# Gated block with block-quantized MLP: load order, engine orders, warm-up, and the inverse of the quantization step

**Trace summary.** One profiled execution on the slowest core, in us unless ns is written; L12 is line 12 of the kernel. 1 busy time (PEld: TensorE's weight loads), 2 busy tenths in 40 slices (PEclk: granted clock), 3 DMA queues, 4 the chain that ended last, 5 costly groups with the idle time before them and its releaser, 6 DMA issues.

```text
span 130.9 us, 2000 instructions; the slowest of 8 cores (128.7 to 130.9 us)
## 1 busy us (share of the span) xinstructions
PE 119.2 (91%) x746; PEld 75.8 (58%) x746; DVE 105.5 (81%) x178; ACT 84.3 (64%) x116; POOL 22.4 (17%) x44
## 2 busy tenths in 40 slices
PE   4980799999999999998999999989999999999990
PEld 4980588488498848364667676834444444444430
DVE  1631993275889999999999949799999999999982
ACT  4503414996977998498999999959999900700000
POOL 2400343004022004857400000000000000630000
PEclk9999559999999999999999999999999999999997
DMA  3989999999999986039499300000000000299135
GB/s 137 141 299 319 295 334 328 333 335 338 363 325 337 281 168 249 0 71 198 113 270 249 71 0 0 0 5 0 0 0 0 0 0 0 26 133 151 20 125 196
DMA packets 6686, 20.33 MB, mean 155 GB/s; under 512 B 788, under 2 KB 788, under 8 KB 5780
## 3 DMA queue, kind: packets, MB, share of 16 engines
q1 hardware_dynamic: 5040, 17.05, 41.3%
q0 software_dynamic: 1632, 3.15, 15.0%
q10 hardware_dynamic: 4, 0.00, 0.0%
HBM read 14.95 MB, written 3.15 MB: 138 GB/s over the span
## 4 chain that ended last, share of the span: by engine, by line
PE 66%; ACT 16%; DMA 7%; issue 3%; DVE 2%; POOL 2%; SPq 1%; DVEq 1%; ACTq 0%; POOLq 0%
PE ps_h L368 13%; PE ps_o L411 11%; PE ps_h L397 10%; PE ps_o L379 8%; DMA fc_raw<-w_fc_dram 7%; PE ps_t L397 5%; PE ps_h L411 5%; PE ps_t L411 5%; PE ps_t L355 4%; ACT hid L567 4%; ACT habs L583 3%; ACT fcT L540 2%; ACT fcT L590 2%; PE ps_t L341 2%; ACT x2n L560 2%
## 5 line engine op out<-in xcount | busy, mean ns | idle before, releaser
L397 PE MATMUL ps_h<-xqT,fcT 128*128 128x512 bf16 x96 | 23.0, 379 | 1.1 <-ACT xqT L540 0.8
L368 PE MATMUL ps_h<-norm,ctx 128*128 128x256 f32 x64 | 17.5, 437 | 4.6 <-ACT norm L540 4.6
L926 DVE TENSOR_TENSOR hq<-hid,hinv 128x1024 int16<-128x1024 f32 (+2 forms) x13 | 19.0, 1464 | 0.1
L368 PEld LDWEIGHTS ps_h<-norm,ctx 128*128 128x128 f32 x64 | 14.0, 224 | 7.2 <-ACT norm L540 4.8
L583 ACT ACTIVATE habs<-hid 128x1024 bf16<-128x1024 bf16 x16 | 16.8, 1066 | 0.8 <-ACT hid L567 0.4
L567 ACT ACTIVATE hid<-ps_h,fc_bias 128x512 f32<-128x512 f32 x24 | 16.1, 697 | 1.5 <-PE ps_h L397 1.5
L355 PE MATMUL ps_t<-eye,fc_raw 128*128 128x128 f32 x64 | 15.2, 280 | 0.6 <-ACT fcT L540 0.5
L397 PEld LDWEIGHTS ps_h<-xqT,fcT 128*128 128x128 bf16 x96 | 8.9, 98 | 10.9 <-issue 1.2
L379 PE MATMUL ps_o<-ctx,act 128*128 128x512 f32 x32 | 14.7, 597 | 0.0
L411 PE MATMUL ps_o<-projT,hq 128*128 128x512 bf16 x64 | 14.1, 379 | 0.0
L356 PE MATMUL ps_t<-eye,fcmagic 128*128 128x128 bf16 x64 | 14.0, 219 | 0.0
(11 more groups left out here) (87 smaller groups left out, 217.2 us busy)
## 6 DMA issues: line engine op xcount, KB each, us to landing
fc_raw<-w_fc_dram SPq DMA_DIRECT2D x3, 1024.0 KB, 23.9
x<-x_dram SPq DMA_DIRECT2D x8, 256.0 KB, 9.0
ctx<-cols_dram SPq DMA_DIRECT2D x4, 512.0 KB, 15.4
ctx<-rows_dram SPq DMA_DIRECT2D x4, 512.0 KB, 19.6
proj_front<-w_proj_dram SPq DMA_DIRECT2D x2, 1024.0 KB, 20.0
proj_tail<-w_proj_dram SPq DMA_DIRECT2D x2, 1024.0 KB, 26.9
x<-y_bias POOLq DMA_DIRECT2D x2, 1024.0 KB, 9.0
out_dram<-x SPq DMA_DIRECT2D x8, 256.0 KB, 2.1
```

The source lines that it names most:

```text
L368: mm = pe.matmul(ps_h[:, b % RING, c * S:(c + 1) * S], cols[:, b, k, c * P:(c + 1) * P], xnT[:, b % RING, k, :], start=(k == 0), stop=(k = ...
L397: mm = pe.matmul(hidden_bank(g, t), fcT[:, k, t * P:(t + 1) * P], xqT[:, k, TOK * g:TOK * (g + 1)], start=(k == 0), stop=(k == KT - 1))
L926: nc.vector.tensor_tensor(hq[g][:, at, tok].bitcast(I16), hid[g][:, at, tok], hinv[:, tok].unsqueeze(1).broadcast_to([P, end - t, tok.stop ...
```

**Timings so far.**

| | before |
|---|---|
| median of 3 runs | 133.34 us (132.44 to 133.5) |
| time of the profiled execution | 132.68 us |
| its span, slowest core (all cores) | 130.9 us (128.7 to 130.9) |
| granted TensorE clock, slowest core, over the span | 0.968 |
| granted TensorE clock, the other seven | 0.985 to 0.987 |
| TensorE, VectorE, ScalarE, GpSimd busy | 91%, 81%, 64%, 17% |
| idle time of TensorE ahead of the first stage's score matmuls | 4.6 us |
| HBM read | 14.95 MB |
| VectorE, one step of the scale chain, 128x512 | 0.29 us |

**Task.**

```python
def block_quant(v, m_bits, bk):                       # 3 bits, blocks of 32 along the last dimension
    vb = v.reshape(*lead, K // bk, bk)
    amax = jnp.max(jnp.abs(vb), axis=-1, keepdims=True)
    e = jnp.floor(jnp.log2(jnp.maximum(amax, tiny)))
    scale = jnp.exp2(e - m_bits)
    q = jnp.round(vb / scale) * scale
...
def _L0_ffn_ref(x, w_fc, b_fc, w_proj, b_proj):
    h = block_quant(x) @ block_quant(w_fc).T + b_fc    # 512 -> 2048
    h = jax.nn.gelu(h, approximate=False)
    return block_quant(h) @ block_quant(w_proj).T + b_proj   # 2048 -> 512
# x, ctx: (32, 256, 512) float32
h = jnp.einsum('eth,efh->etf', layernorm(x), ctx)      # scores, 256 x 256 for each batch
x = x + tanh(g_xattn) * jnp.einsum('etf,efh->eth', gelu_tanh(h), ctx)   # mix
x = x + tanh(g_ffn) * _L0_ffn_ref(layernorm(x), w_fc, b_fc, w_proj, b_proj)
```

**Patch.** All loads are issued in another order: the first batch's columns come third, the fc weights later. TensorE's, ScalarE's and VectorE's programs are reordered throughout. ScalarE begins with the copies of "xn" 0 and 1 instead of the magnitudes of the first fc chunk. The warm-up matmuls ahead of the first scores go from 8 to 20. The inverse of a quantization step, which took three VectorE instructions from the largest magnitude (mask, step, inverse), takes two (mask and flip, then bounded add), and the step itself is made from the inverse on GpSimd, in parallel with the first multiplication by the inverse. The projection's scales are changed in the same way.

```diff
-WARM = (20, 36, 8)
+WARM = (20, 36, 8, 20)
...
-STEP_TO_INVERSE = 254 << 7
-
-
-TURNS = ([("xn", 0), ("xn", 1), ("fc", 0), ("fc", 1)] + [("xn", n) for n in range(2, 7)]
-         + [("fc", 2), ("xn", 7), ("xq", 0), ("fc", 3)] + [("xq", n) for n in range(1, 4)]
-         + [("fc", n) for n in range(4, 16)] + [("xq", n) for n in range(4, 8)])
+INVERSE_TO_STEP = 254 << 7
+GREATEST = 251 << 7
+
+
+TURNS = ([("xn", n) for n in range(0, 7)] + [("fc", 0), ("fc", 1), ("xn", 7)] + [("xq", n) for n in range(0, 3)]
+         + [("fc", 2), ("fc", 3), ("xq", 3)] + [("fc", n) for n in range(4, 16)] + [("xq", n) for n in range(4, 8)])
 TURN = {step: n for n, step in enumerate(TURNS)}
...
             load_x(0)
             load_x(1)
+            load_cols(0)
+            load_x(3)
             load_x(2)
-            load_cols(0)
+            load_x(7)
+            load_rows(0)
+            load_x(5)
+            load_x(4)
+            load_cols(1)
+            load_x(6)
             load_fc(0)
-            load_x(3)
-            load_x(4)
-            load_x(5)
-            load_fc(1)
-            load_rows(0)
-            load_x(6)
-            load_x(7)
-            load_fc(2)
-            load_cols(1)
-            load_cols(2)
             load_rows(1)
             load_proj(0)
+            load_cols(3)
+            load_cols(2)
+            load_fc(1)
             load_proj(1)
-            load_cols(3)
             load_rows(2)
+            load_fc(2)
+            load_proj(2)
             load_fc(3)
-            load_proj(2)
             load_proj(3)
             load_rows(3)
+            load_fc(4)
             load_biases()
-            load_fc(4)
...
+            def step(out, inverses, done):
+
+                nc.gpsimd.tensor_scalar(out.bitcast(I16), inverses.bitcast(I16), -1.0, float(INVERSE_TO_STEP),
+                                        ALU.mult, ALU.add).then_inc(done, 1)
+
+            def proj_step(half):
+                at = slice(2 * DC * half, 2 * DC * (half + 1))
+                pool.wait_ge(pinv_done, half + 1)
+                step(pstep[:, at], pinv[:, at], pstep_done)
+
+            def hidden_step(g):
+                pool.wait_ge(hinv_done, g + 1)
+                if g > 0:
+                    pool.wait_ge(hq_ready, ROUNDS_BEFORE[g])
+                step(hstep[:], hinv[:], hstep_done)
...
+            proj_step(0)
+            proj_step(1)
             norm2(3)
+            hidden_step(0)
             add_bias(1)
+            hidden_step(1)
...
             turn("xn", 0)
             warm(WARM[2])
             turn("xn", 1)
-            warm(WARM[2])
+            warm(WARM[3])
             scores(0)
+            mix(0)
+            turn("xn", 2)
+            turn("xn", 3)
+            mix(1)
+            scores(1)
+            turn("xn", 4)
+            turn("xn", 5)
+            mix(2)
+            mix(3)
+            turn("xn", 6)
             turn("fc", 0)
             turn("fc", 1)
-            turn("xn", 2)
-            mix(0)
-            turn("xn", 3)
-            mix(1)
-            turn("xn", 4)
-            turn("xn", 5)
-            scores(1)
-            turn("xn", 6)
-            turn("fc", 2)
-            mix(2)
-            mix(3)
+            scores(2)
             turn("xn", 7)
             turn("xq", 0)
-            scores(2)
+            turn("xq", 1)
             scores(3)
+            turn("xq", 2)
+            mix(4)
+            turn("fc", 2)
             turn("fc", 3)
-            mix(4)
+            turn("xq", 3)
             mix(5)
-            turn("xq", 1)
-            turn("xq", 2)
-            turn("xq", 3)
+            fc(0, 0)
+            turn("fc", 4)
+            turn("fc", 5)
             mix(6)
             mix(7)
-            fc(0, 0)
+            turn("fc", 6)
             fc(0, 1)
-            turn("fc", 4)
-            turn("fc", 5)
+            turn("fc", 7)
...
-            magnitudes_fc(0)
             copy("xn", 0)
             copy("xn", 1)
-            magnitudes_fc(1)
             gelu1(0)
-            copy("fc", 0)
-            copy("fc", 1)
-            norm1(2)
             copy("xn", 2)
             copy("xn", 3)
-            magnitudes_fc(2)
+            norm1(2)
+            magnitudes_fc(0)
+            gelu1(1)
             norm1(3)
             copy("xn", 4)
+            norm2(0)
             copy("xn", 5)
-            gelu1(1)
-            norm2(0)
             copy("xn", 6)
-            copy("fc", 2)
             magnitudes_proj(0)
+            copy("fc", 0)
+            magnitudes_fc(1)
+            copy("fc", 1)
+            norm2(1)
             copy("xn", 7)
             magnitudes_proj(1)
-            norm2(1)
+            copy("xq", 0)
+            copy("xq", 1)
             gelu1(2)
-            copy("xq", 0)
+            magnitudes_fc(2)
+            gelu1(3)
+            copy("xq", 2)
+            magnitudes_proj(2)
+            copy("fc", 2)
+            load_gelu()
+            copy("fc", 3)
+            copy("xq", 3)
             magnitudes_fc(3)
-            gelu1(3)
-            copy("fc", 3)
-            load_gelu()
-            magnitudes_proj(2)
-            copy("xq", 1)
             magnitudes_proj(3)
-            copy("xq", 2)
-            copy("xq", 3)
+            copy("fc", 4)
+            copy("fc", 5)
             norm2(2)
             magnitudes_fc(4)
...
-            def step(out, powers, done):
-                nc.vector.tensor_scalar(out, powers, TINY, 2.0 ** -MBITS, ALU.max, ALU.mult).then_inc(done, 1)
-
-            def inverse(out, steps, done):
-
-                nc.vector.tensor_scalar(out.bitcast(I16), steps.bitcast(I16), -1.0, float(STEP_TO_INVERSE),
-                                        ALU.mult, ALU.add).then_inc(done, 1)
+            def turned_exponents(out, values, done):
+
+                nc.vector.tensor_scalar(out.bitcast(I16), values.bitcast(I16), EXPONENT16, EXPONENT16,
+                                        ALU.bitwise_and, ALU.bitwise_xor).then_inc(done, 1)
+
+            def inverse(out, exponents, done):
+
+                nc.vector.tensor_scalar(out.bitcast(I16), exponents.bitcast(I16), float(GREATEST), float((MBITS - 1) << 7),
+                                        ALU.min, ALU.add).then_inc(done, 1)
...
-            def hidden_powers(g):
+            def hidden_inverse(g):
                 dve.wait_ge(hboth_done, g + 1)
-                nc.vector.tensor_scalar(hexp[:].bitcast(I16), hexp[:].bitcast(I16), EXPONENT16, None,
-                                        ALU.bitwise_and).then_inc(hmask_done, 1)
-
-            def hidden_steps(g):
+                turned_exponents(hexp[:], hexp[:], hmask_done)
                 dve.wait_ge(hmask_done, g + 1)
-                step(hstep[:], hexp[:], hstep_done)
-                dve.wait_ge(hstep_done, g + 1)
-                inverse(hinv[:], hstep[:], hinv_done)
+                inverse(hinv[:], hexp[:], hinv_done)
 
             def hidden_scales(g):
                 hidden_one(g)
                 hidden_other(g)
                 hidden_both(g)
-                hidden_powers(g)
-                hidden_steps(g)
+                hidden_inverse(g)
...
             norm1(0)
             norm1(1)
             stats1(2)
-            magic_fc(0)
             norm1(2)
             norm1(3)
             stats1(3)
-            magic_fc(1)
+            residual1(0)
             stats1(4)
-            residual1(0)
             residual1(1)
             stats2(0)
-            magic_fc(2)
-            round_x(0)
+            magic_fc(0)
             residual1(2)
             residual1(3)
             stats2(1)
+            round_x(0)
+            magic_fc(1)
+            round_x(1)
             proj_scales(0)
-            round_x(1)
+            magic_fc(2)
+            residual1(4)
             proj_int(0)
-            residual1(4)
             residual1(5)
             stats2(2)
             proj_int(1)
             magic_fc(3)
             residual1(6)
             residual1(7)
-            stats2(3)
+            magic_fc(4)
             proj_scales(1)
             proj_int(2)
-            magic_fc(4)
+            round_x(2)
             hidden_max(0, 0)
+            stats2(3)
+            hidden_max(0, 1)
             proj_rounded(0)
-            round_x(2)
+            hidden_max(0, 2)
             proj_int(3)
-            hidden_max(0, 1)
-            hidden_max(0, 2)
             round_x(3)
             proj_rounded(1)
             hidden_max(0, 3)
             hidden_scales(0)
             round_hidden(0, 0)
             round_hidden(0, 1)
+            round_hidden(0, 2)
             hidden_max(1, 0)
-            round_hidden(0, 2)
             hidden_max(1, 1)
             round_hidden(0, 3)
             hidden_max(1, 2)
             hidden_max(1, 3)
             hidden_scales(1)
-            for n in range(0, 9):
+            for n in range(0, 7):
                 round_hidden(1, n)
-            for n in range(4, 8):
-                residual2(n)
```

(109 more changed lines are left out.)

**Estimate beforehand.** The prediction took TensorE as the bound, busy 91% of the span and holding 66% of the chain of waits. It summed 133.3 - 5.8 (start and clock) - 0.6 (inverse chain) + 0.3 (new waits) = 127.2 us, range 124.5 to 131.0.

**After the run.** Change in run time: -1.1%.

Over 20 runs each, the changed kernel takes 0.9886 of the time before (95% interval 0.9856 to 0.9916): about 131.4 us against 132.9 us, 1.5 us less. The forecast was 127.2 us. Left out of this ratio are executions in which cores of one die ran longer at a lower clock: ten of the twenty of the changed kernel, at 133.0 to 148.0 us.

The account below looks back on a forecast made before the run.

Parts of the forecast that it names:

- The first scores start 3.8 us earlier and run at full clock, worth another 2.0 us: Kernel start: earlier copies and warm-up put first scores at about 10.2 us; with the clock's 2.0 us, 5.8 us together.
- ScalarE and VectorE "are idle for much of the first 25 us, so the whole schedule can shift left": First 25 us: idle time on both engines lets the earlier start, counted at 5.8 us, reach the end.
- The loads arrive ahead of their uses: Loads, about 15 MB at some 330 GB/s: they still arrive before use when the schedule shifts left.
- 0.6 us from the shorter inverse chain: VectorE's quantization inverse: about 0.3 us returned per group, near 0.6 us in all.
- 0.3 us back for new waits: Between the rewritten engine orders: new waits may take about 0.3 us back.
- The strongest rival: ScalarE meets late loads between copies and GELUs; two or three 3 us waits halve the clock: about 135 us; slower 0.07.

Follow-up runs that it names:

- variant with every load: Changed kernel with ScalarE copying fc 2, fc 3 and xq 3 and loading its GELU table before the third projection chunk's magnitudes: 0.9739 of before, 131.86 us.

**Why the prediction was wrong, and in what it was right.**

The main cause of the small gain: the end follows one instruction at a fixed distance, and that instruction hardly moved. It is the third normalization on ScalarE: the layer norm of token tiles 4 and 5 behind the first stage, which waits for the residual of tile 5, and that for mix 5, the last product of those two tiles on TensorE. From it to the last residual it takes 71.13 to 71.17 us on all 8 cores of the changed kernel, and it started only 0.17 us earlier (53.50 to 53.33 us on average), although the first score matmuls ended 5.7 us earlier. The time was lost between the two: TensorE makes three more transposes ahead of mix 5, and idles where it had been busy without a break. The other 1.1 us of the gain came from inside the distance, 72.24 to 71.15 us. Together that is the 1.3 us by which the last residual moved on average.

That the end hangs on the normalization and not on the residual ahead of it was tested. With mix 5 moved ahead of three transposes in the changed kernel, the magnitudes of a projection chunk moved behind three copies on ScalarE, and the residual of tile 5 moved up on VectorE, that residual came 3.3 us earlier, but the normalization 0.8 us later, as ScalarE now waited 3.81 us (core 0) for a transposed weight tile; the distance behind it stayed at 71.15 to 71.19 us, and the last residual came 0.8 us later as well.

- **The first scores start 3.8 us earlier and run at full clock, worth another 2.0 us: right.** The start moved by 3.9 us (14.04 to 10.14 on average), and the end of the first scores by 5.7 (19.54 to 13.81), which leaves 1.8 us for the clock. On core 0 the sixteen matmuls went from 6.71 to 3.67 us.
- **ScalarE and VectorE "are idle for much of the first 25 us, so the whole schedule can shift left": the step that failed.** The reading is right (core 0 of the kernel before: busy 9.84 and 11.97 of 25 us), the conclusion is not. An engine that is idle early can't use the time if its operands are made later. ScalarE's program now has the fc and projection magnitudes later, and between 40 and 50 us it was busy 9.75 of 10 us on core 3 of the changed kernel, against 9.23 before. On that core the scores ended 5.3 us earlier and the residual of tile 5 came 0.47 us earlier. Of the 4.8 us between, 2.7 are three more transposes of quantized tokens (xq 1, 2 and 3) that TensorE now makes ahead of mix 5; in the kernel before they stood behind it, from 47.51 to 50.23 us. Another 1.5 are idle time of TensorE: 0.69 right behind the scores, for ScalarE's GELU, and 0.82 at 44.3 us, for ScalarE's copy behind 1.91 us of magnitudes of a chunk that landed at 41.86. The last 0.6 is more busy time of TensorE (31.34 us in all, against 28.02), which I can't attribute. The transposes aren't the whole cause: with only the start of the change put into the kernel before, TensorE idled 1.9 to 3.0 us between the same two points on each core, half of it or more for the first weight load and the work on it. Starting the scores 1.86 us later in the changed kernel with 36 more warm-up matmuls, on a chip where the granted clock was 0.86 at 20 to 40 us on four cores, moved the normalization by 1.2 us: there about two thirds of the front's time reached the end.
- **The loads arrive ahead of their uses: missed on the slowest core.** Its scores started earliest (9.62 us), but TensorE idled 0.64 us for a load of context rows and ScalarE 1.21 us for a weight chunk, the third projection chunk landed at 43.8 us, 1.9 us after that of another core (core 3), and its residual of tile 5 came at 49.19 us. The cores' residuals now spread over 3.3 us (45.86 to 49.19) against 2.2 before (46.58 to 48.73), and the time is that of the slowest. With the loads of two chunks (2.1 MB) left out, the changed kernel on another chip, whose granted clock was 0.86 at 20 to 40 us on four cores, took as long as a variant with every load (ratios to before 0.9738 and 0.9739, each good to 0.007). So the sum of bytes did not hold it there; that on the slowest core it is the time at which a chunk lands, against ScalarE's order, was read from the trace and not tested.
- **0.6 us from the shorter inverse chain: nothing of it reached the end.** From the first hidden matmul of the second token group to the last residual, core 3 took 41.22 us in both kernels (84.67 to 125.89 and 83.11 to 124.33), and TensorE was busy all of it. VectorE saves an instruction of 0.29 us for each group and then waits 0.51 us for the step that GpSimd makes.
- **0.3 us back for new waits: far too small**, as the 1.5 us of idle time of TensorE above shows. What did come as a gain, and was not forecast, are 1.1 us between the third normalization and the first hidden matmul of the second token group. There ScalarE is nearly full (busy 30.18 of 31.01 us before, 29.16 of 29.91 after, core 3) and makes 43 instructions instead of 45: two copies of transposed fc weights (1.07 us together) now stand ahead of the normalization, in time in which it would otherwise wait for GpSimd. This was read from the traces and not run by itself; every kernel with these copies ahead had a distance of 71.1 to 71.2 us, and the kernel before with only its start changed kept the 72.24 us.
- **The strongest rival** (ScalarE meets late loads between copies that TensorE needs, 135 us) named a right place with too high a price: such waits took part of the front's gain but cost nothing beyond it, and the clock stayed at 1.00 on this chip.

**What to carry to other kernels.**

Before adding up what a faster start is worth, find the first instruction of the part in which the engines run without a break, and follow back what it waits for: an early gain counts by what moves that instruction. Measure the distance from it to the end on several cores; where it agrees to a few hundredths of a us, only two questions are left, what moves its start and what shortens the distance. And two engines with idle time early don't mean that a schedule can shift: moving work of an in-order engine away from one wait can open a longer one before it.

**What was unexpected of the hardware.**

Small GpSimd operations here took as long as the VectorE instruction beside them. Timeline of the changed kernel, core 3:

```profile
49.33 2.26 DVE L875 TENSOR_TENSOR projT<-proj_front,pinv 128x2048 int16<-128x2048 f32 x1
49.50 2.14 POOL L283 TENSOR_SCALAR rstd<-mv 128x2 f32<-128x2 f32 x1 [18.32 <-DVE mv L757]
...
85.79 2.29 DVE L933 TENSOR_TENSOR hq<-hid,hinv 128x2048 int16<-128x2048 f32 x1
85.84 2.72 POOL L306 TENSOR_SCALAR hstep<-hinv 128x512 int16<-128x512 int16 x1 [11.31 <-DVE hinv L771]
88.59 1.23 DVE L943 TENSOR_TENSOR hq<-hq,hstep 128x2048 bf16<-128x2048 int16 x1 [0.51 <-POOL hstep L306]
```

The step of the hidden quantization took 2.72 us beside an instruction of 2.29 us, where VectorE needed 0.29 us for the same size. In the chain to the third normalization, a 128x2 operation on GpSimd (L283) takes 2.14 us in both kernels, beside a VectorE instruction of 2.26 us that began 0.17 us before it and ended 0.05 us before it; its shortest was 0.19 us. The Trainium skill's page "SBUF — State Buffer", section "Who interferes with whom", says that a VectorE instruction with two SBUF inputs and a GpSimd one that reads SBUF exclude each other and the later one blocks entirely; the traces agree, with 2.14 us beside such an instruction against 0.19 us at the shortest. Those two microseconds lie on the path that sets the end, before and after the change.

On the two other chips, cores 0 to 3 of the changed kernel or its variants had a granted clock of 0.86 over 20 to 40 us and the others 0.91 to 0.96; on the first chip it was 1.00 there on all cores. Core 3 of the changed kernel on the last chip:

```profile
20.00:30.00 10.00, 10.00 (x49) 6.95 (x48) 6.21 (x17) 7.00 (x11) 2.78 (x8) 0.86 0.99 313
30.00:40.00 10.00, 10.00 (x67) 8.82 (x66) 8.41 (x18) 8.80 (x12) 1.23 (x4) 0.86 0.98 329
40.00:50.00 10.00, 10.00 (x77) 7.10 (x76) 8.60 (x20) 9.39 (x11) 0.00 (x0) 1.00 1.00 326
```

From 40 to 50 us the clock was 1.00 again, with TensorE still full. An experiment on idle time of TensorE can be blind on such a chip: in that stretch the same core idled 0.82 us on the first chip, and here that gap is not there.
